# Turning the own rows' normalized tiles by DMA transposes instead of TensorE transposes

### What is the reference?

```python
xn = layernorm(x)                                  # x: 8192 x 2048
q, k, v = (heads(xn @ W.T) for W in (Wq, Wk, Wv))  # 16 heads of 128
s = 30 * tanh(q @ k.T / sqrt(128) / 30)            # each row sees the last 1024 keys
attn = softmax(where(allowed, s, min)) @ v
g = silu(xn @ binarize(Wf).T + bias)
y = x + (attn @ Wo.T) * g
```

### Which lines change?

The transposes of the tiles 8 to 15 leave the programs of TensorE and ScalarE. The SyncE queue issues two transposing transfers per tile, straight from `xn` to `xo`, in order with those of the values. The normalization of a tile waits until the transfers of the tile two before it have ended, and the sums over `xo` wait for all of them.

```diff
@@ tensor_program
             for i in range(7):
                 pe_product(e, n, i)
-                if n < 8 and i in (3, 4):
-                    pe_transpose_x(e, n + 8, i - 3)
@@ act_norm
-        if t >= 2:
+        if t >= 10:
+            e.wait_ge(x_dma[p], 32 * ((t - 8) // 2))
+        elif t >= 2:
             e.wait_ge(x_tp, 2 * (t - 1))
@@ scalar_program
-                if n < 8 and i in (4, 5):
-                    act_evict_x(e, n + 8, i - 4)
@@ vec_xo_sums
-                e.wait_ge(x_out, 32)
+                e.wait_ge(x_dma[0], 128)
+                e.wait_ge(x_dma[1], 128)
@@ new
+    def sp_x(e, t):
+        e.wait_ge(normed, t + 1)
+        for half in range(2):
+            i = (2, 1)[half] if t % 2 == 0 else (0, 3)[half]
+            c = 128 * ((t - 8) // 2)
+            e.dma_start(out=xo[i][:, :, c:c + 128], in_=xn[t % 2][:, 1024 * half:1024 * half + 1024],
+                        transpose=True).then_inc(x_dma[t % 2], 16)
@@ sync_program
-        for v in range(1, 8):
-            sp_v(e, 2 * (v - 1), v)
+        for n in range(NA):
+            if n < 8:
+                sp_x(e, n + 8)
+            if n % 2 == 0:
+                sp_v(e, n, n // 2 + 1)
```

More of the change, by code:

```diff
@@ L124, in build_nc @@
     x_out = sem("x_out")
+    x_dma = [sem(f"x_dma{i}") for i in range(2)]
     blk_half = sem("blk_half")
```

### What does the profiler show before the change?

The page is one execution under the profiler, slowest core; times in us unless marked ns, Lnnn a source line. Parts: engine busy times, 40 slices in busy tenths (PEclk is TensorE's granted clock), DMA queues, the critical chain, the costliest instruction groups (busy, mean ns, idle before and its releaser), DMA issues.

```text
span 892.5 us, 17840 instructions; the slowest of 8 cores (884.3 to 892.5 us)
## 1 busy us (share of the span) xinstructions
PE 842.3 (94%) x6072; PEld 536.1 (60%) x6072; DVE 611.2 (68%) x996; ACT 455.1 (51%) x600; POOL 135.9 (15%) x156
## 2 busy tenths in 40 slices
PE   0799999999988999999999999999999999999995
PEld 0597444444433455555555555555578888888884
DVE  2576777757866666766666665555577888898883
ACT  3661435421111887878878787887877732100000
POOL 3000000000000000000000000000004435444433
PEclk9899999999999999999999999999999999999998
DMA  8996966837688557486655738467545444688952
GB/s 203 241 237 157 199 131 133 145 54 118 119 134 138 94 106 120 83 147 108 107 96 109 134 55 141 73 84 125 106 72 113 84 84 94 141 240 175 235 197 95
DMA packets 74694, 116.73 MB, mean 131 GB/s; under 512 B 53488, under 2 KB 54640, under 8 KB 65392
## 3 DMA queue, kind: packets, MB, share of 16 engines
q0 software_dynamic: 12672, 83.89, 49.4%
q1 hardware_dynamic: 61936, 31.71, 16.1%
HBM read 161.71 MB, written 8.40 MB: 191 GB/s over the span
## 4 chain that ended last, share of the span: by engine, by line
PE 85%; DMA 6%; issue 4%; DVE 3%; ACT 1%; POOL 0%; POOLq 0%; DVEq 0%; ACTq 0%
PE ps L368 46%; PE ps L385 16%; PE ps L424 7%; PE ps L436 7%; PE ps L326 5%; DMA wrow<-wfr 4%; PE ps L407 3%; DMA xb<-xs 2%; PE ps L309 1%; DVE alphac L828 1%; DVE stats L596 0%; DVE w1buf L740 0%; DVE fs L691 0%; DVE w1buf L757 0%; ACT xn L503 0%
## 5 line engine op out<-in xcount | busy, mean ns | idle before, releaser
L544 ACT ACTIVATE tbuf<-ps 128x512 f32<-128x512 f32 x288 | 159.8, 598 | 65.3 <-PE ps L436 59.2
L368 PE MATMUL ps<-xo,raw 128*128 128x512 bf16 x768 | 181.2, 382 | 0.0
L550 ACT ACTIVATE ebuf<-tbuf 128x1536 bf16<-128x1536 f32 x96 | 142.4, 1483 | 8.8
L368 PE MATMUL ps<-xo,wsum 128*128 128x512 bf16 x576 | 135.6, 379 | 2.6 <-DVE wsum L665 2.6
L368 PEld LDWEIGHTS ps<-xo,raw 128*128 128x128 bf16 x768 | 75.5, 98 | 86.3 <-issue 1.6
L524 ACT ACTIVATE wbuf<-ps 128x512 f32<-128x512 f32 x51 | 30.4, 596 | 146.0 <-PE ps L385 107.8
L368 PEld LDWEIGHTS ps<-xo,wsum 128*128 128x128 bf16 x576 | 56.3, 98 | 66.9 <-issue 3.1
L737 DVE TENSOR_TENSOR wbuf<-ps,wbuf 128x512 f32<-128x512 f32 x51 | 35.2, 690 | 52.7 <-PE ps L368 45.3
L740 DVE TENSOR_TENSOR w1buf<-ps,wbuf 128x512 f32<-128x512 f32 x51 | 35.2, 690 | 32.3 <-PE ps L368 25.2
L436 PE MATMUL ps<-qo,kh 128*128 128x128 bf16 (+1 forms) x192 | 53.0, 326 | 3.3 <-DVE qo L754 3.3
L1009 POOL TENSOR_TENSOR g<-z,bias 128x512 bf16<-128x512 f32 x32 | 46.0, 1440 | 61.7 <-DVE z L792 59.2
(11 more groups left out here) (127 smaller groups left out, 1341.2 us busy)
## 6 DMA issues: line engine op xcount, KB each, us to landing
xb<-xs POOLq DMA_DIRECT2D x16, 1024.0 KB, 12.2
raw<-wv POOLq DMA_DIRECT2D x16, 1024.0 KB, 10.4
raw<-wk POOLq DMA_DIRECT2D x16, 1024.0 KB, 10.4
wrow<-wfr POOLq DMA_DIRECT2D x16, 512.0 KB, 11.5
raw<-wq POOLq DMA_DIRECT2D x8, 1024.0 KB, 8.8
xr<-xs SPq DMA_DIRECT2D x8, 1024.0 KB, 8.9
y<-xr SPq DMA_DIRECT2D x7, 1024.0 KB, 9.2
fr<-wf POOLq DMA_DIRECT2D x4, 1024.0 KB, 10.0
```

The costliest lines, as they stand in the source:

```text
L368: mm = e.matmul(acc(n, role), w_array(wi, ia)[:, dk], rows[ib][:, dk, lo * 128:hi * 128], start=(first and dk == 0), stop=(dk == 7), skip_ ...
L544: e.activation(tbuf[:, c % 3], ps[:, SCORES[k % 3]], AF.Tanh, scale=float(SCALE / CAP)).then_inc(tanhed, 1)
L550: e.activation(ebuf[:, (3 * a + t) % 4], tbuf[:], AF.Exp, scale=float(CAP)).then_inc(exped, 1)
```

### How long did it take before?

| what | value |
|---|---|
| time, median of 3 runs | 895.15 us (893.17 to 938.1) |
| the profiled execution | 894.2 us, span of the slowest core 892.5 us |
| TensorE busy | 842.3 us (94%) |
| VectorE / ScalarE busy | 611.2 us (68%) / 455.1 us (51%) |
| chain that ended last, by engine | PE 85%, DMA 6%, issue 4%, DVE 3%, ACT 1% |
| transposes by TensorE on that chain (line 309) | 1% |

### What was predicted before the run?

The prediction took TensorE to bound the kernel in the eight quads with a transposed tile. From 895.2 us it took 7.2 us of transposes, giving 888, then allowed 2 us of stalls: 890 us, range 885 to 910.

### Faster or slower?

Change in run time: +4.1%.

The changed kernel takes 934.64 us (median of 5 runs) against 893.22 us: it is slower, by a ratio of 1.0412 with a 95% interval of 1.0385 to 1.044. The prediction was 890 us. The profiled execution took 929.86 us.

A forecast was written before the change was run, and what follows sets the result against it.

The forecast's parts named there:

- The gain of 7.2 us: TensorE's chain in eight quads: sixteen transpose batches of 0.45 us leave it, and all 7.2 us should reach the end.
- the 2 us of stalls: Last quads of the eight: SyncE queue lag beyond the buffers' slack was to take 2 us off the gain.
- the slack of two quads: A tile's buffer is written again two quads later, which was to take most of the queue's few microseconds of lag.
- The sum of the shares: DMA engines: sixteen new transfers at some 1.6 us each, about 25 us, lift the load from 67% to roughly 91%.
- The way to the other side: Pairs slow to 13 us, four double quads take 39 us, not 26, ending near 940 us; over 2% slower: 0.12.
- the named wait: In ScalarE's order, the normalization waits ahead of copies TensorE needs, once pairs slow each other to 13 us.

### Why was the prediction wrong?

**The main cause.** The new transposing transfers met loads of 1 MB that start close together, and both then took several times their usual time. On the slowest core a pair of the values' transposes took 42 to 46 us to land, where none took over 17.7 us before, and TensorE stood for 40.5 us in all behind the buffer that the values' pairs read. In the worst stretch the DMA engines showed a share of 1.39 and moved 52 GB/s. Holding the loads of x until the own rows' transfers had landed, with all transfers kept, brought the ratio from 1.0412 to 1.0038. Leaving out the weights' loads of seven quads brought 885.8 and 888.55 us, with no wait left on TensorE's chain from 83 to 200 us.

**The gain of 7.2 us was right.** Sixteen batches of 0.45 us leave TensorE's chain; a quad went from 12.98 to 12.07 us, and a core that was hardly hit ended at 885.8 us, where the mean core before took 889.2 us.

**The step that failed is the 2 us of stalls.** The prediction took the SyncE queue as the narrow place: a pair holds it for 9 to 10 us, three pairs come to 28 to 31 us in two quads of 24.2 us, so it falls behind by a few microseconds, which the slack of two quads takes. But 9 to 10 us is not a price that a pair carries with it. With no load in flight a pair held the queue for 2.5 us and landed in 3.2 us. In both places that the prediction read, a load of 1 MB had been issued 0.4 to 0.7 us ahead of the pair, and the pair's first transfer landed 1.0 us behind that load. With more loads beside it a pair took up to 46 us, and the stalls were 40.5 us on the slowest core and not 2. The price depends on what else is in flight, so three pairs could not be priced from one.

**The sum of the shares was no safeguard.** The load was summed to about 91% of the engines' time, which leaves room. Shares add only while a packet's time stays the same. In the slow stretch a transposing transfer took 7.3 us of all engines, not 1.6. And the amount is not what matters: the kernel before, with five loads taken away and no transfer added, became slower by a ratio of 1.0176, because three weights' loads then started within 7 us beside a values' pair.

**What starts the transfers was read, but not what starts beside them.** The normalization of a tile lets two things go at once: its transposing transfers, and, for five of the eight tiles, the load into the buffer that it has read. On the slowest core a load of weights followed 0.5 us behind in four of these five places. So new pairs start together with two loads of 1 MB, and a values' pair comes while they run. In the kernel before, each of the 112 values' transposes issued from 70 to 230 us on the eight cores had one load in flight when it was issued, and took at most 12.2 us. With the change 52 of 227 transposing transfers had two or three, and they took 10.4 to 46.4 us.

**The way to the other side was half right, and its number near by luck.** It named 940 us, near the 934.64 measured, by way of pairs of 13 us in all four double quads and the normalization's wait in ScalarE's order. On the slowest core that wait is only 2.6 us; the wait that costs is the values' buffer, in two places. On two of the eight cores the named wait did cost most: there the normalization waited 19.0 and 24.1 us, and TensorE 14.0 and 19.1 us behind it; these cores took 894.4 and 905.3 us.

**Rivals that fell.** That the transposing transfers only pile up behind each other: with one pair in flight at a time the kernel still took 916.43 us, a ratio of 1.0161, and with three or more other transposing transfers but no load in flight a transfer landed in at most 5.1 us. What part of the loss went with the number of transposing transfers in flight is not shown, as the waits of that run also moved the pairs in time.

**What stays open.** What happens inside the engines was not shown. The meeting does not always end badly: one core went through the same program with 3.4 us of waits while another stood for 40.5 us, and no run tells what decides it.

The Trainium skill, page "Advanced Engine Details and Errata", section "X-Bar Transpose (TRN2)", states that transposing DMAs are as fast as regular ones. By that rule the 256 KB of one would take about a quarter of a 1 MB load's time (an estimate), and the trace comes near it where no load is in flight (3.2 us, where a load takes 9 to 10), but not beside several loads, where it took up to 46 us; the measurement decides.

### What carries over to other kernels?

Price a transfer by what will be in flight with it, not by its mean: read its time to landing once with loads beside it and once without, and look at which loads the same event lets go. Before work is moved from an engine to the DMA queues, list the loads that will be in flight when each new transfer is issued, and those that start soon after. A DMA share above 1 together with a falling rate was the mark of the hold-up here (1.39 at 52 GB/s); the share alone was not, as the kernel before had 1.16 at 177 GB/s from 92 to 100 us. When a kernel runs on several cores, compare all of them: here the loss was unequal, 885.8 to 928.0 us for the same program, because the collisions were.

### What was not expected of the hardware?

A transposing transfer of 128 x 1024 lands in 3.1 to 5.5 us with no load in flight, in about 10 us where one load of 1 MB is in flight at its issue (median 9.4 us in the kernel before), and in 8 to 46 us where two or three are; in the slow stretches the loads then take up to 40 us instead of 10 to 12.

A transposing transfer never landed ahead of a load that was in flight when it was issued. In the seven traces, from 70 to 230 us, there are 685 such transfers whose load still had over 5.5 us to go, longer than any of them needed with no load in flight; all 685 landed 0.6 us or more behind that load, though a load moves four times as many bytes. Whether they wait for it or share its pace is not shown.

Taking loads away made a kernel slower (909.01 against 893.31 us), as the queue order had kept them apart. The granted clock of TensorE fell to 0.50, its lower level of 1.2 GHz, while the engine stood for 30 us; after that stand it was 0.81 in the mean of the next 8 us, so each stand costs some of the time behind it as well.
